# Two expert stages with the first products turned: weights stationary, token columns moving

**Trace summary.** How to read it: one execution, slowest core, us unless ns; L and a number is a source line. 1 busy time by engine, 2 the same in 40 slices (tenths; PEclk the granted TensorE clock), 3 DMA queues, 4 the chain that set the end, 5 groups by cost and what they waited for, 6 DMA issues and landing times. The chain is left out here.

```text
span 1215.7 us, 29944 instructions
## 1 busy us (share of the span) xinstructions
PE 1032.3 (85%) x7991; PEld 810.2 (67%) x7992; DVE 743.2 (61%) x2370; ACT 569.4 (47%) x1311; POOL 448.3 (37%) x549
## 2 busy tenths in 40 slices
PE   1999999999999962999999999956888788189996
PEld 1687777877777751777777777745667677156664
DVE  4667777877778763344444443334878886446664
ACT  3567666666665640445544444322444444023332
POOL 2445666566665532000000000024677774212222
PEclk9799999999999975999999999988989998589999
DMA  4113221122211213344444433334633331444441
GB/s 136 33 39 105 87 63 57 60 85 76 74 57 45 72 49 95 96 127 125 128 126 126 128 94 85 86 94 162 209 117 111 126 105 53 113 105 103 109 113 50
DMA packets 153537, 116.26 MB, mean 96 GB/s; under 512 B 87695, under 2 KB 141249, under 8 KB 153218
## 3 DMA queue, kind: packets, MB, share of 16 engines
q1 hardware_dynamic: 112082, 57.46, 17.5%
q10 hardware_dynamic: 30816, 28.63, 7.7%
q0 software_dynamic: 10576, 29.41, 7.0%
HBM read 51.82 MB, written 45.92 MB: 80 GB/s over the span
## 5 line engine op out<-in xcount | busy, mean ns | idle before, releaser
L1461 PE MATMUL e_first<-w_high,e_z_cols 128*128 x824 | 175.1, 315 | 21.3 <-DMA e_z_cols<-z_rows 21.0
L1560 DVE SCALAR_TENSOR_TENSOR e_hidden<-e_first,e_act_out 128x352 f32<-128x352 f32 x103 | 54.1, 525 | 164.9 <-ACT e_act_out L1506 164.1
L1192 PE MATMUL a_out<-a_v_ones,a_probs 128*128 128x65 f32 x1024 | 138.8, 279 | 0.0
L1192 PEld LDWEIGHTS a_out<-a_v_ones,a_probs 128*128 128x128 f32 x1024 | 125.1, 193 | 14.7 <-issue 14.7
L1677 POOL IOTA a_first_numbers<- 128x2 int32 x1 | 0.1, 124 | 339.9 <-POOLq L70 339.9
L522 POOL DMA_INDIRECT z_rows<-r_z_halves,r_slot_idx x96 | 96.3, 1003 | 66.1 <-issue 32.7
L1461 PEld LDWEIGHTS e_first<-w_high,e_z_cols 128*128 128x128 f16 x824 | 81.0, 98 | 57.3 <-issue 21.8
L1565 DVE TENSOR_TENSOR e_hidden_low<-e_hidden_cols,e_hidden_high 128x384 f16<-128x384 f32 (+1 forms) x142 | 84.3, 593 | 48.3 <-ACT e_hidden_high L1515 48.2
L1506 ACT ACTIVATE e_act_out<-e_first 128x352 f32<-128x352 f32 x103 | 47.8, 464 | 135.3 <-PE e_first L1461 135.3
L835 ACT ACTIVATE a_probs<-a_scores,a_latent_bias,a_k_scales 128x256 f32<-128x256 f32 x128 | 65.3, 561 | 94.8 <-PE a_scores L1178 71.8
L1461 PE MATMUL e_first<-w_low,e_z_cols 128*128 x412 | 96.0, 315 | 0.0
(11 more groups left out here) (338 smaller groups left out, 2770.2 us busy)
## 6 DMA issues: line engine op xcount, KB each, us to landing
y_rows<-e_y_rows ACTq DMA_DIRECT2D x103, 128.0 KB, 1.7
w_stage<-in_v ACTq DMA_DIRECT2D x64, 128.0 KB, 2.3
w_stage_first<-in_w SPq DMA_DIRECT2D x18, 352.0 KB
a_ctx_in<-in_ctx SPq DMA_DIRECT2D x32, 192.0 KB, 3.0
e_token_rows<-z_rows ACTq DMA_DIRECT2D x39, 129.0 KB, 2.3
residual<-in_x SPq DMA_DIRECT2D x16, 256.0 KB, 2.9
z_rows<-r_z_halves SPq DMA_DIRECT2D x16, 256.0 KB, 2.2
a_y_shared<-y_rows SPq DMA_DIRECT2D x16, 256.0 KB, 2.9
```

What stands on the lines that cost most here:

```text
L1192: ins = pe.matmul(O[t][:, h * (D + 1):(h + 1) * (D + 1)], pm[x][:, jt, t * P:(t + 1) * P], va[p][:, jt, h, :], start=i + x == 0, stop=i + ...
L1461: ins = pe.matmul(GU[p][f][:, 0:F], x[z][:, k, :], w[:, ds(off, F)], start=(k == 0 and x is xh and w is wh), stop=(k == KC - 1 and x is xl))
L1560: v.scalar_tensor_tensor(hs[p][:], GU[p][1][:, 0:F], 1.0 / WSCALE, act_out[:], ALU.mult, ALU.mult).then_inc(hidden_done, 1)
```

**Old kernel.**

| | us |
|---|---|
| median of 3 runs | 1219.15 (1216.03 to 1219.25) |
| span of the profiled execution | 1215.7 |
| TensorE busy, whole span | 1032.3 (85%) |
| layer 0's experts, 484.1 to 800.6: PE, DVE, ACT busy of 316.5 | 315.65, 130.59, 145.63 |
| layer 1's experts, 1070.0 to 1205.0: PE, DVE, ACT busy of 135.0 | 122.76, 81.17, 44.32 |
| layer 0: one tile, from 103 activations between 484.3 and 799.6 | 3.09 |
| layer 1: one tile, from 39 bias additions between 1070.1 and 1202.7 | 3.49 |

**Reference program.**

```python
# layer 0: 8 experts of width 352, the best 2 of each token, and a shared one
g = einsum('nc,eic->nei', xf, W1); u = einsum('nc,eic->nei', xf, W2)
h = silu(g) * u
o = einsum('nei,eci->nec', h, W3)
y = einsum('nec,ne->nc', o, comb)
shared = silu(x @ Ws1.T) * (x @ Ws2.T) @ Ws3.T
# layer 1: 8 experts of width 512, the best one of each token
h = gelu(einsum('nc,ech->neh', x, W1) + b1)      # the chosen expert's row
o = (einsum('nh,ehc->nec', h, W2) + b2) * score
```

**Change tried.** The operands of the first products change places: a chunk of up to 128 columns of weights is stationary and the 128 z columns move, so that the product comes out with the hidden unit on partitions and the token along the row. In layer 0 a tile has 2 x 3 x 2 x 3 = 36 products of 128 columns instead of 12 of 352 (the third chunk of F = 352 has 96 weight columns); in layer 1 it has 4 x 2 x 3 = 24 of 128 instead of 6 of 512. The transposes and their PSUM banks go. The bias of layer 1 is now one number a partition and is added by the Gelu activation, which is issued once per chunk, instead of by VectorE. Silu and its product run over 384 columns instead of 352, and the split reads SBUF instead of PSUM. `b1` is loaded as 128 x 32 columns instead of broadcast rows.

```diff
-            g["b1"] = right("b1_rows", [P, E * F1], F32)
+            g["b1"] = right("b1_columns", [P, E * F1 // P], F32)
...
-        act_out = sb("act_out", [P, F])
-        hs = [sb(f"hidden{p}", [P, F]) for p in range(2)]
+        act_out = sb("act_out", [P, HW])
+        hs = [sb(f"hidden_cols{p}", [P, HW]) for p in range(2)]
...
-        NH = 1 if layer == 0 else 2
-        HT = [pb(f"hidden_cols{p}") for p in range(NH)]
...
-                        for k in range(KC):
-                            for x, w in ((xh, wh), (xh, wl), (xl, wh)):
-                                for f in range(NF):
-                                    off = e * (NF * F) + (k * EW * NF * F + f * F) if layer == 0 else e * (KC * F1P) + k * F1P
-                                    ins = pe.matmul(GU[p][f][:, 0:F], x[z][:, k, :], w[:, ds(off, F)],
-                                                    start=(k == 0 and x is xh and w is wh), stop=(k == KC - 1 and x is xl))
+                        for f in range(NF):
+                            for n, (o, m) in enumerate(chunks):
+                                for k in range(KC):
+                                    for x, w in ((xh, wh), (xh, wl), (xl, wh)):
+                                        off = e * (NF * F) + (k * EW * NF * F + f * F + o) if layer == 0 else e * (KC * F1P) + (k * F1P + o)
+                                        ins = pe.matmul(GU[p][f][0:m, n * P:(n + 1) * P], w[:, ds(off, m)], x[z][:, k, :],
+                                                        start=(k == 0 and x is xh and w is wh), stop=(k == KC - 1 and x is xl))
                         ins.then_inc(first_done, 1)
                     experts.ahead()
-                    i, p = s - 1, (q + 1) % 2
-                    if within(i, tiles):
-                        pe.wait_ge(hlow, count(i - NH + 1))
-                        pe.wait_ge(hidden_done, i + 1)
-                        for n, (o, m) in enumerate(chunks):
-                            ins = pe.transpose(HT[p % NH][0:m, n * P:(n + 1) * P], hs[p][:, o:o + m], g["ident"][:])
-                        ins.then_inc(h_turned, 1)
...
-                            act.activation(act_out[:], GU[p][0][:, 0:F], ACT.Silu, scale=1.0 / WSCALE).then_inc(act_done, 1)
+                            act.activation(act_out[:], GU[p][0][:, 0:HW], ACT.Silu, scale=1.0 / WSCALE).then_inc(act_done, 1)
                         else:
-                            act.wait_ge(h_turned, count(i - 1))
-                            act.wait_ge(biased, i + 1)
-                            act.activation(hs[p][:], act_out[:], ACT.Gelu).then_inc(hidden_done, 1)
+                            e = experts.of(0)
+                            act.wait_ge(hlow, count(i - 1))
+                            act.wait_ge(first_done, i + 1)
+                            for n, (o, m) in enumerate(chunks):
+                                ins = act.activation(hs[p][:, o:o + m], GU[p][0][:, o:o + m], ACT.Gelu, scale=1.0 / WSCALE, bias=g["b1"][:, ds(e * NCH + n, 1)])
+                            ins.then_inc(hidden_done, 1)
+                    if layer == 1:
+                        experts.ahead()
...
-                        act.activation(hh[p][:].rearrange("p k s -> p (k s)"), HT[p % NH][:, 0:HW], ACT.Copy).then_inc(hhigh, 1)
+                        act.activation(hh[p][:].rearrange("p k s -> p (k s)"), hs[p][:], ACT.Copy).then_inc(hhigh, 1)
...
-                    if within(i, tiles) and layer == 1:
-                        e = experts.of(0)
-                        v.wait_ge(hidden_done, count(i))
-                        v.wait_ge(first_done, i + 1)
-                        v.scalar_tensor_tensor(act_out[:], GU[p][0][:, 0:F], 1.0 / WSCALE, g["b1"][:, ds(e * F, F)], ALU.mult, ALU.add).then_inc(biased, 1)
...
-                        v.scalar_tensor_tensor(hs[p][:], GU[p][1][:, 0:F], 1.0 / WSCALE, act_out[:], ALU.mult, ALU.mult).then_inc(hidden_done, 1)
+                        v.scalar_tensor_tensor(hs[p][:], GU[p][1][:, 0:HW], 1.0 / WSCALE, act_out[:], ALU.mult, ALU.mult).then_inc(hidden_done, 1)
...
-                        v.tensor_tensor(hl[p][:].rearrange("p k s -> p (k s)"), HT[p % NH][:, 0:HW], hh[p][:].rearrange("p k s -> p (k s)"), ALU.subtract).then_inc(hlow, 1)
+                        v.tensor_tensor(hl[p][:].rearrange("p k s -> p (k s)"), hs[p][:], hh[p][:].rearrange("p k s -> p (k s)"), ALU.subtract).then_inc(hlow, 1)
...
-        biases = [(g["b1"][:], a["b1"].rearrange("(o e) f -> o (e f)", o=1).to_broadcast([P, E * F1])),
+        biases = [(g["b1"][:], a["b1"]),
```

More of the change, by code:

```diff
@@ L1405, in phase_experts @@
         first_done, act_done, hidden_done = (sem(x) for x in ("first_done", "act_done", "hidden_done"))
-        h_turned, hhigh, hlow, y_done, y_out, blank = (sem(x) for x in ("h_turned", "hhigh", "hlow", "y_done", "y_out", "blank"))
+        hhigh, hlow, y_done, y_out, blank = (sem(x) for x in ("hhigh", "hlow", "y_done", "y_out", "blank"))
         tokens_landed = [sem(f"tokens_landed{p}") for p in range(NZ)]
-        biased, y_biased, slot_step = sem("biased"), sem("y_biased"), sem("slot_step")
+        y_biased, slot_step = sem("y_biased"), sem("slot_step")
         next_weights = NextWeights(nc, g, a, c) if layer == 0 else None
@@ L1447, in _ @@
             def _(pe):
-                pe.wait_ge(blank, NH)
+                if layer == 0:
+                    pe.wait_ge(blank, 4)
                 experts = experts_on(pe)
@@ L1486, in _ @@
             def _(act):
+                experts = experts_on(act)
                 def step(s, q, filling):
@@ L1513, in step @@
                         act.wait_ge(y_done, count(i - 1))
-                        act.wait_ge(h_turned, i + 1)
-                        act.activation(hh[p][:].rearrange("p k s -> p (k s)"), HT[p % NH][:, 0:HW], ACT.Copy).then_inc(hhigh, 1)
+                        act.wait_ge(hidden_done, i + 1)
+                        act.activation(hh[p][:].rearrange("p k s -> p (k s)"), hs[p][:], ACT.Copy).then_inc(hhigh, 1)
                     i, p = s - 2, q % 2
@@ L1522, in step @@
                         next_weights.high(act, s - FIRST, q)
-                over_tiles(act, step, tiles, None, next_weights)
+                over_tiles(act, step, tiles, experts if layer == 1 else None, next_weights)
             @block.vector
@@ L1540, in _ @@
                     v.sem_inc(next_weights.low_done, 1)
-                for bank in HT:
-                    v.memset(bank[:], 0.0).then_inc(blank, 1)
+                if layer == 0:
+                    for first in GU:
+                        for bank in first:
+                            v.memset(bank[:], 0.0).then_inc(blank, 1)
                 experts = experts_on(v)
@@ L1548, in step @@
                     i, p = s, q % 2
-                    if within(i, tiles) and layer == 1:
-                        e = experts.of(0)
-                        v.wait_ge(hidden_done, count(i))
-                        v.wait_ge(first_done, i + 1)
-                        v.scalar_tensor_tensor(act_out[:], GU[p][0][:, 0:F], 1.0 / WSCALE, g["b1"][:, ds(e * F, F)], ALU.mult, ALU.add).then_inc(biased, 1)
                     if layer == 1:
                         experts.ahead()
-                    i, p = s, q % 2
                     if within(i, tiles) and layer == 0:
-                        v.wait_ge(h_turned, count(i - 1))
+                        v.wait_ge(hhigh, count(i - 1))
+                        v.wait_ge(hlow, count(i - 1))
                         v.wait_ge(act_done, i + 1)
-                        v.scalar_tensor_tensor(hs[p][:], GU[p][1][:, 0:F], 1.0 / WSCALE, act_out[:], ALU.mult, ALU.mult).then_inc(hidden_done, 1)
+                        v.scalar_tensor_tensor(hs[p][:], GU[p][1][:, 0:HW], 1.0 / WSCALE, act_out[:], ALU.mult, ALU.mult).then_inc(hidden_done, 1)
                     i, p = s - 1, (q + 1) % 2
@@ L2037, in lay_out @@
         "w_red": T_(i["L1_ffn_w_red"]), "wg1": i["L1_ffn_wg"],
-        "v1": i["L1_ffn_W1"], "b1": i["L1_ffn_b1"], "v2": i["L1_ffn_W2"], "b2": i["L1_ffn_b2"],
+        "v1": i["L1_ffn_W1"], "b1": columns(*i["L1_ffn_b1"]), "v2": i["L1_ffn_W2"], "b2": i["L1_ffn_b2"],
     }
```

**Effect.** Change in run time: +13.4%.

The changed kernel takes 1379.3 us (median of 4 runs, 1376.8 to 1384.6), the kernel before 1217.6 beside it: ratio 1.134, 95% interval 1.132 to 1.137. It is 162 us slower.

A forecast was written before the change was run, and what follows sets the result against it. TensorE, at full clock, was taken to bound both stages. Layer 0's +15 us (narrow loads at 0.08) and layer 1's -27 sum to -12, giving 1207 us, range 1172 to 1262; faster 0.50, within 0.3% 0.13, slower 0.37.

The forecast's parts named there:

- three pairs last 0.16 us, so the offsets mostly hide: First products: offsets cost 46 + 32 ns on TensorE's queue, 12 instead of 4 a tile, mostly hidden behind three pairs.
- The contrary case: Offsets and loads hold short pairs to 0.08 us: layer 0 loses 0.76 us x 103, layer 1 gains 10; about 1287.
- the likeliest case: Layer 0, loads of 96 columns: a pair takes about 0.08 us, 2.27 us replace 2.12, +15 us.
- the other case: Layer 0, loads of 96 columns go as fast as full ones: 1.97 us replace 2.12, -15 us.
- Layer 1: the mechanism: Layer 1: transposes and most waiting go, four Gelus replace VectorE's bias; about 2.8 us a tile, -27 us.
- the queue's term: TensorE's queue, first products: offsets of 46 + 32 ns mostly hide, so nothing was added to the sum.

**Why the prediction was wrong.**

**The main cause.** The queue in front of TensorE (registers and addresses), not the array, sets the pace of both stages after the change, and the kernel went from 1217.6 to 1379.3 us. Cutting the first products in pieces of 128 columns gave each three products two register operations for the weights' addresses (24 instead of 8 a tile in layer 0, 16 instead of 4 in layer 1), and the queue needs 0.24 us for three products with them, where the array needs 0.17. With the first products' weights at a fixed address, everything else as in the changed kernel, the time fell from 1379.3 to 1189.0 us. With one register offset for all first products of a tile it was 1192.5. (The first leaves out the choice of the expert, the second that of the chunk; both issue as many products.)

**The step that failed: "three pairs last 0.16 us, so the offsets mostly hide".** The prediction set the recorded durations, 46 + 32 ns, against 0.16 us for three loads and products, and took the recorded durations for all that the operations take. Taking only the 32 ns operation away cut the queue's time for three products from 0.24 to 0.12 us and the whole to 1210.4 us. The starts in the trace of before had shown it. These are the operations ahead of the first products, kernel before, 702.80 to 703.60:

```profile
L1461 PEldq ALU_OP  x4: 32/32/36, 702.9 to 703.5; - x4
L1461 PEldq FUSED_REGOPS  x3: 46/46/46, 702.8 to 703.3; - x3
```

In narrower stretches, the first pair of `ALU_OP` begins at 702.88 and the second at 703.39: six products with four operations took 0.51 us of the queue, 0.25 per three. There three products lasted 0.45 us, and the queue stayed ahead.

The prediction also never added up the queue for a whole tile. In layer 0 of the kernel before, the queue's operations make about 2.7 us of a tile's 3.09, so there was little room. (This is an estimate: the operations counted in the trace, each at its usual distance to the start of the next, 0.124 and 0.113 us for the two address operations, 0.36 for the load of the expert's number.) Sixteen more address operations at about 0.12 us make 4.6; the tile took 4.55.

**The contrary case had the right mechanism, sized too small.** The prediction named one strong case against itself: offsets and loads hold every pair of load and product to 0.08 us, 1287 us in all, which lies outside its own range of 1172 to 1262. This is what happened to the products (0.24/3). It left out that a queue which no longer runs ahead hides nothing else either. The load of the next expert's number (0.30 us recorded), with its address and the wait behind it, holds the queue for 0.58 us (706.26 to 706.84) and came out as a pause of about half a microsecond ahead of the second products, 52.4 us in layer 0 where it had been 0.5. Moving that load behind the second products left the time at 1384.0 us. So layer 0's tile grew by 1.46 us, not 0.76. Of its 4.55 us, the queue's operations at the same distances make about 4.5: 3.6 for 30 address operations, the rest for the expert's number, the waits and the loop.

**Narrow loads: the likeliest case was wrong, but without effect.** Loads of 96 columns are longer (122 against 96 ns) but do not set the pace: with a fixed address, wide and narrow products were 0.056 us apart. The likeliest case had put the narrow pairs at 0.08 us, and so layer 0 at +15 us. For the array alone, the other case, narrow loads as fast as full ones and -15 us, was nearer: first products of 2.02 us replace 2.12 of products and transposes, about -10, and layer 0's tile with the fixed address was 3.02 us instead of 3.09.

**Layer 1: the mechanism was right, and buried.** The forecast was 2.8 us a tile once transposes and VectorE's bias go, -27 us. With the fixed address it is 2.87 (before 3.44, counted alike; the prediction's 3.49 is the distance of the bias additions); in the changed kernel the same queue makes it 3.77, +13 us instead of -27. The forecast of 1207 us is thus near what the array and the other engines take (1189.0 us with the fixed address); the queue's term, put at nearly nothing, was the miss.

**Turning as such** does not cost the time: cutting the products the same way without turning them took 1397.2 us (one run), more than the change.

**What to carry to other kernels.**

Before cutting products into shorter ones, work out TensorE's queue for one step like an engine of its own: each address that is worked out from a register, register loads, waits, the loop; and read its time from the distance between the starts of its operations, not from their durations. A product that gets shorter keeps its address work, so work that hid behind 0.15 us products shows behind 0.056 us ones. Count the distinct addresses first: as many turned products took 1192.5 us when they all read one offset (which leaves out the choice of the chunk).

**What the runs showed of the hardware.**

A register operation on TensorE's queue takes far more than its record: the one of 46 ns held the queue for 0.124 us and the one of 32 ns for 0.113, whether one load and product or three stood behind it. Why is not settled; no run looked into it. A product whose address is in a register is not slow by itself (0.17 us for three when one address served a whole tile), and f16 loads and products of 128 moving columns ran at 0.056 us a pair, also with 96 weight columns. An idle TensorE put down to "issue" (52.4 us in layer 0) with the other engines waiting for it was here the queue's own time.
